# Router logits with y as the moving operand, copied by ScalarE and turned by two transposes

### What is the reference?

```python
def ffn(x, gate_w, w_gate, w_up, w_down, sw_gate, sw_up, sw_down, shared_gate_w):   # x: y, the normalised tokens
    logits = einsum('bsh,eh->bse', x, gate_w)                  # 8 experts
    probs = softmax(logits)
    top_w, top_i = top_k(probs, 2)
    top_w = top_w / sum(top_w)
    combine = einsum('bsk,bske->bse', top_w, one_hot(top_i, 8))
    h = silu(einsum('bsh,ehi->besi', x, w_gate)) * einsum('bsh,ehi->besi', x, w_up)
    moe_out = einsum('besh,bse->bsh', einsum('besi,eih->besh', h, w_down), combine)
    shared_out = (silu(x @ sw_gate) * (x @ sw_up)) @ sw_down
    return moe_out + shared_out * sigmoid(x @ shared_gate_w)

x = x + tanh(g_xattn) * attention(ctx_512, layernorm(x))       # scores, top 76 of 256 per row, symmetrised
x = x + tanh(g_ffn) * ffn(layernorm(x), ...)
```

### Which lines change?

The logits of a batch take four matmuls, in which the small router matrix is the stationary operand and 256 tokens of y move; the result, 20 rows by 256 tokens, is copied to SBUF by ScalarE, and two transposes of 128 tokens, issued after slot 0's second chunk, bring it back to tokens on partitions. DVE does slot 0's multiply before the routing, and ScalarE does the routing's tanh after slot 0's `hidden_hi`.

```diff
-                for r in range(2):
-                    for k in range(KD):
-                        at = slice(k * NTOK + r * P, k * NTOK + (r + 1) * P)
-                        base = r * 2 * CW
-                        pe.matmul(misc_ps[:, base:base + 2 * CW], yT_hi[:, b, at], gw[:, k, :],
-                                  start=(k == 0), stop=False, skip_group_check=True)
-                        last = pe.matmul(misc_ps[:, base:base + CW], yT_lo[:, b, at], gw[:, k, 0:CW],
-                                         start=False, stop=(k == KD - 1), skip_group_check=True)
+                for k in range(KD):
+                    at = slice(k * NTOK, (k + 1) * NTOK)
+                    pe.matmul(misc_ps[0:2 * CW, 0:NTOK], gw[:, k, :], yT_hi[:, b, at],
+                              start=(k == 0), stop=False, skip_group_check=True)
+                    last = pe.matmul(misc_ps[0:CW, 0:NTOK], gw[:, k, 0:CW], yT_lo[:, b, at],
+                                     start=False, stop=(k == KD - 1), skip_group_check=True)
+                last.then_inc(logitT_ready, 1)
+
+            def turn_logits(b):
+
+                pe.wait_ge(lgT_copied, b + 1)
+                for r in range(2):
+                    last = pe.transpose(misc_ps[:, r * 2 * CW:(r + 1) * 2 * CW], lgT[:, r * P:(r + 1) * P],
+                                        ident[0:2 * CW, 0:2 * CW])
                 last.then_inc(logit_ready, 1)
...
                 gate_up(s, between={0: lambda: logits(g), 2: lambda: transpose_comb(g)}.get(m))
+                if m == 0:
+                    turn_logits(g)
...
+            def copy_lgT(b):
+                act.wait_ge(logitT_ready, b + 1)
+                act.activation(lgT[:, :], misc_ps[0:2 * CW, 0:NTOK], ACT.Copy).then_inc(lgT_copied, 1)
...
                 if m == 0:
-                    act.wait_ge(dz_done, g + 1)
-                    act.activation(tdz[:, :, :], dz[:, :, :], ACT.Tanh, scale=0.5).then_inc(tdz_done, 1)
+                    copy_lgT(g)
...
                 if m != 7 or g + 1 == NB:
                     hidden_hi(s)
+                if m == 0:
+                    act.wait_ge(dz_done, g + 1)
+                    act.activation(tdz[:, :, :], dz[:, :, :], ACT.Tanh, scale=0.5).then_inc(tdz_done, 1)
...
                 if m == 0:
                     if b < NB:
                         topk_rounds(b, 0, 1)
-                    route_first(g)
-                    route_second(g)
...
                 hidden(s)
+                if m == 0:
+                    route_first(g)
+                    route_second(g)
```

More of the change, by code:

```diff
@@ L195, in build @@
         cT = sb("cT", [E, NTOK])
+        lgT = sb("lgT", [2 * CW, NTOK])
         c_sb = sb("c_sb", [P, 2, NTOK])
@@ L227, in build @@
         first_rows_done = sem("first_rows_done")
+        logitT_ready, lgT_copied = sem("logitT_ready"), sem("lgT_copied")
         lg_copied, tail_lo_done = sem("lg_copied"), sem("tail_lo_done")
```

### Where does the old version spend its time?

How to read it: one execution, slowest core, us unless ns; L and a number is a source line. 1 busy time by engine, 2 the same in 40 slices (tenths; PEclk the granted TensorE clock), 3 DMA queues, 4 the chain that set the end, 5 groups by cost and what they waited for, 6 DMA issues and landing times.

```text
span 173.4 us, 3659 instructions
## 1 busy us (share of the span) xinstructions
PE 168.0 (97%) x1344; PEld 155.0 (89%) x1344; DVE 132.6 (76%) x439; ACT 75.4 (43%) x140; POOL 84.7 (49%) x92
## 2 busy tenths in 40 slices
PE   7999999999999999999999999999999999999993
PEld 2425559999999999999999999999999999999992
DVE  0799979998998897999979897999778712433452
ACT  3569723893455443422261635322524234222330
POOL 2476949799999342622234405522352134133231
PEclk9999999999999999999999999999999999999999
DMA  4995652525000000111000000210000002010001
GB/s 124 321 400 212 181 181 80 165 44 169 2 2 6 2 0 4 15 16 64 0 0 2 4 0 0 34 54 6 4 2 0 4 0 30 5 61 0 0 4 61
DMA packets 4882, 9.79 MB, mean 56 GB/s; under 512 B 480, under 2 KB 3120, under 8 KB 4864
## 3 DMA queue, kind: packets, MB, share of 16 engines
q1 hardware_dynamic: 4816, 9.47, 18.4%
q0 software_dynamic: 48, 0.08, 0.1%
HBM read 7.98 MB, written 1.05 MB: 52 GB/s over the span
## 4 chain that ended last, share of the span: by engine, by line
PE 87%; DVE 10%; issue 1%; DVEq 0%; ACT 0%
PE gate L441 28%; PE up L441 25%; PE down L472 8%; PE down L474 8%; PE down L480 8%; DVE work L720 4%; DVE top L716 3%; PE gate L505 2%; PE misc L406 1%; PE misc L404 1%; PE misc L389 1%; PE misc L381 1%; PE sim_ps L474 1%; PE sim_ps L480 1%; PE sim_ps L472 1%; PE up L327 1%
## 5 line engine op out<-in xcount | busy, mean ns | idle before, releaser
L978 POOL TENSOR_TENSOR h_lo<-h,h_hi 128x512 fp32r<-128x512 f32 (+1 forms) x36 | 42.1, 1169 | 71.7 <-ACT h_hi L638 68.4
L638 ACT ACTIVATE h_hi<-h 128x512 fp32r<-128x512 f32 (+1 forms) x32 | 19.4, 606 | 40.7 <-DVE h L856 34.3
L441 PE MATMUL gate<-yT_hi,w_hi 128*128 128x256 f32 x136 | 35.8, 286 | 0.2
L441 PE MATMUL gate<-yT_hi,w_lo 128*128 128x256 f32 x136 | 34.6, 278 | 0.0
L441 PE MATMUL up<-yT_hi,w_lo 128*128 128x256 f32 x128 | 32.5, 277 | 0.0
L441 PE MATMUL up<-yT_hi,w_hi 128*128 128x256 f32 x128 | 32.5, 277 | 0.0
L972 POOL TENSOR_TENSOR w_lo<-raw,w_hi 128x1024 fp32r<-128x1024 f32 (+1 forms) x13 | 29.9, 2313 | 3.5 <-ACT w_hi L546 2.7
L472 PE MATMUL down<-w_hi,h_hi 128*128 128x256 f32 x125 | 31.2, 280 | 0.0
L474 PE MATMUL down<-w_lo,h_hi 128*128 128x256 f32 x125 | 31.0, 278 | 0.0
L852 DVE TENSOR_TENSOR h<-gate,c_sb 128x512 f32<-128x512 f32 (+1 forms) x24 | 15.4, 641 | 15.2 <-ACT gate L620 14.5
L441 PE MATMUL gate<-yT_lo,w_hi 128*128 128x256 f32 x136 | 26.8, 278 | 0.0
(11 more groups left out here) (156 smaller groups left out, 270.1 us busy)
## 6 DMA issues: line engine op xcount, KB each, us to landing
raw<-wpack SPq DMA_DIRECT2D x12, 512.0 KB, 4.2
xs<-x SPq DMA_DIRECT2D x4, 256.0 KB, 8.1
out<-xs SPq DMA_DIRECT2D x8, 128.0 KB, 1.8
c_sb<-cT SPq DMA_DIRECT2D x4, 128.0 KB
raw<-wpack SPq DMA_DIRECT2D x1, 256.0 KB, 3.7
qk_sb<-qk_in SPq DMA_DIRECT2D x1, 192.0 KB, 7.1
qk_sb<-qk_in SPq DMA_DIRECT2D x1, 96.0 KB, 2.4
const_sb<-const POOLq DMA_DIRECT2D x1, 80.0 KB, 3.5
```

The costliest lines, as they stand in the source:

```text
L441: last = pe.matmul(banks[half][s % 2][:, q * NTOK:(q + 1) * NTOK], w[:, wk], y_part[:, g, k * NTOK:(k + 1) * NTOK], start=(y_part is yT_hi ...
L638: act.activation(h_hi[:, s % 3, 0:cols], h32[:, s % 2, 0:cols], ACT.Copy).then_inc(hhi_done, 1)
L978: pool.tensor_tensor(h_lo[:, s % 3, 0:cols], h32[:, s % 2, 0:cols], h_hi[:, s % 3, 0:cols].bitcast(F32), ALU.subtract).then_inc(hlo_done, 1)
```

### What were the times without the change?

| | before |
|---|---|
| median of 3 runs | 177.22 us |
| profiled execution | 175.2 us, span 173.4 us |
| PE busy | 168.0 us, 97% |
| DVE busy | 132.6 us, 76% |
| ACT busy | 75.4 us, 43% |
| GpSimd busy | 84.7 us, 49% |
| chain that ended last | PE 87%, DVE 10%, issue 1% |
| granted TensorE clock | 0.998 |

### What was predicted before the run?

The prediction took PE, busy for 97% of the span, to set the time. It summed 177.2 - 0.8 + 0.2 = 176.6 us and, given the spread of earlier runs, put 176.4 us, between 174.9 and 177.7 us.

### Faster or slower?

New time over old: 1.0141, so slower.

The changed kernel takes 178.70 us (median of 10 runs, 178.29 to 179.86). The ratio is 1.0141 with a 95% interval from 1.0100 to 1.0182: slower by 1.0 to 1.8%, where I had forecast no change to speak of, slightly on the fast side. The profiled execution of the change took 179.88 us, with a span of 178.0 us.

The account below looks back on a forecast made before the run.

Parts of the forecast that it names:

- The routing comes later: Batch 0: routing delayed by slot 0's multiply and the wait for silu; counted as cancelling the earlier multiply's gain, net nothing.
- the gain of the earlier multiply: Batch 0's slot 2: PE started 0.2 us late behind DVE's multiply, which now comes first; a small gain.
- The saving: Logits of each batch: 0.45 us of matmuls plus 0.25 us of transposes replace 0.91 us; 0.8 us less over four batches.
- The copy by ScalarE: Batches 1 and 2: copy ends near 63.66, PE reaches the transposes near 63.72; perhaps 0.1 us lost in each.
- The strongest way to slower: Copy and late `comb` stall PE 0.6 us every batch, 2.4 against 0.8 gained: 178.8 us; slower by over 1%: chance 0.10.

### Why was the prediction wrong?

**The main cause.** The change moved batch 0's routing (VectorE's small operations from the logits to the weights `comb`) behind slot 0's multiply, and there GpSimd was running its subtractions for the low parts of `h` and of the weights. Two of the small operations, with both inputs in SBUF, stood still until GpSimd's instruction ended: 1.20 us in place of 0.20 and 2.25 us in place of 0.18, 3.07 us together. With nothing added to the change but a wait of GpSimd for batch 0's `comb`, both took under 0.2 us and the kernel took 176.19 us, 1.0030 times the kernel before (0.9982 to 1.0078), where the change stands at 178.70 us, 1.0141 times (1.0100 to 1.0182). The old logit matmuls in the new order were slow too: 179.94 us, 1.0263 times (1.0136 to 1.0390), with a PE wait of 2.64 us for `comb`.

The Trainium skill states this in "SBUF — State Buffer", section "SBUF: two separate sides": VectorE and GpSimd share a pair of SBUF ports as an exclusive lock, taken by a VectorE operation in a two-port mode or with two SBUF inputs (these last only against a GpSimd operation that reads SBUF), or by a GpSimd operation, for the whole instruction, and whoever comes second is fully blocked. The trace agrees beside GpSimd's wide subtractions: the blocked operations end within 0.05 us of GpSimd's. It also agrees on what is spared: a multiply with one input in PSUM kept its 0.68 us beside a GpSimd subtraction of 2.43 us. It doesn't show the block beside GpSimd's small operations: before, a comparison with two SBUF inputs took 0.19 us, its usual time, inside an operation of GpSimd on two columns that the profile gives 0.73 us.

**The routing comes later, "so `comb` may reach its transposes in slot 2 barely in time: I count the two as cancelling."** This is the step that failed. The prediction set the gain of the earlier multiply against the later routing, and called it even. I took the routing's length from where it had stood, and never asked what GpSimd does in the new place, so the 3.07 us stood in the sum at nothing. The hint was in the trace of before: there one routing operation took 0.90 us in batch 0 and 0.16 us later, and ended with a GpSimd subtraction. `comb` came at 37.08 us, and PE, which by its steps had come to that point at 34.7, stood idle for 2.27 us. With GpSimd held back `comb` came in time, so the rest of the step was nearly right.

**How the delay reached the end.** Not by PE's wait for `comb` alone. VectorE works in order, so all that it does behind the routing came about 3 us later, and by the code PE's slot 4 (a slot is two chunks of hidden columns, nine make a batch) waits for the last of it that belongs to slot 2, which shares its banks. Counted from slot 0's first matmul, slot 4 began at 40.59 - 25.88 = 14.71 us before, at 45.25 - 26.85 = 18.40 us after:

```profile
40.59 0.28 PE L441 MATMUL gate<-yT_hi,w_hi 128*128 128x256 f32 x1
```

```profile
45.25 0.28 PE L449 MATMUL gate<-yT_hi,w_hi 128*128 128x256 f32 x1
```

VectorE was done with that operation at 44.95, so even without a slower clock PE could hardly have started sooner. From slot 0's first matmul to the end the change loses 3.61 us (147.98 in place of 144.37). Of these 3.21 went away when GpSimd held back; the other 0.40 us stayed, with the routing starting later behind the multiply and slot 4 waiting 0.60 us.

**The clock.** Behind PE's idling the granted clock was 0.58 over the next 4.1 us, mostly its 1.2 GHz level. That looks like a second cost, and in the profiled run it isn't: with dummy matmuls in the wait the clock stayed at 1.00, and the way from slot 0 to the end was 148.00 us against 147.98, since PE then came sooner to slot 4 and waited there for 1.32 us.

**The saving: four wide matmuls for eight narrow ones, less two transposes at 0.13 us each, "so 0.2 us less" a batch.** Half right. The four wide matmuls did save 0.45 us a batch, as computed from the step of 0.113 us. But the transposes of 20 rows, with the idle step ahead of them and the slow second matmul behind, cost 0.43 us, not 0.25. I had priced them by a group of four turned tiles (0.51 us); that a group has losses at its ends, which four share and two don't, would fit the two numbers, but wasn't tested. The term was 0.02 us a batch in place of 0.2: the distance between the later batches is 36.22 us before and after. The new logits in the old order of VectorE and ScalarE gave 176.01 us, a ratio of 0.9995 (0.9933 to 1.0058).

**The copy by ScalarE, which PE waits for, "just fits".** Right: in batch 1 it ended at 68.10 us, before the transposes at 68.43, and the profile shows no wait of PE for it.

**The strongest way to slower**, a stall of 0.6 us in every batch by the copy and the late `comb`, had nearly the right time, 178.8 us, by luck, and partly the right wait: the late `comb`. The copy stalled nothing, and the cost was one delay, in batch 0, where GpSimd still has the weights to split.

**The sizes.** The two profiled runs differ by 3.61 us from slot 0 on, the medians by 2.4 us. The stage in front of slot 0, which the change doesn't touch, took 25.2 to 27.9 us over six profiled runs, which moves single runs by more than the rest of that difference. How the runs without a profile split wasn't seen, so why the medians lie closer together stays open.

### What carries over to other kernels?

When an operation is moved on VectorE, read GpSimd's line of the timeline at the new place: a 0.2 us operation with two SBUF inputs, or a small copy or cast within SBUF, can last as long as the wide GpSimd instruction beside it, here up to 2.3 us. A wide instruction on GpSimd off the critical path is cheap only as long as no chain of small VectorE operations falls upon it; a single wait that held GpSimd back took 3.2 us out of the way from slot 0 to the end. And a saving of matmul steps is to be netted against what it costs to turn the result, measured in a group of the same size.

### What did the runs show of the hardware that I had not expected?

- A cast of 4 columns from uint32 to float, with one SBUF input, was held as well: 1.25 us in place of 0.17 us, beside a GpSimd subtraction of 1.30 us. So was a copy of 2 columns in every later batch of the change, 1.26 us in place of 0.17.
- VectorE's top-k operations, with one SBUF input of 256 columns, weren't held: the two maxima took 0.75 us together beside a GpSimd subtraction of 2.43 us, as they do elsewhere.
- PE idle for 2.27 us was followed by a granted clock of 0.58 over 4.1 us. With PE busy in that time on dummy matmuls it stayed at 1.00. Five of 12 executions of the change show a mean clock of 1.00 in spite of the wait.
